# Up-weight adapter products as 64-row halves beside the gate's, in a decoder kernel on one core

## The chip, the cores and the metric

The kernel runs on one core of a Trainium2 chip. The metric is the device time of one execution in microseconds; a kernel's time is the median of its runs. A second record of one execution, taken by the hardware profiler, gives the rows below.

## What is computed

The reference is one decoder layer on 32 sequences of 64 tokens, 512 wide (2048 tokens in all), in float32. Three blocks follow one another, each with a layer norm ahead and a residual sum behind: a block with 4-bit weights and low-rank adapters, an autocorrelation block, and a routed low-rank expert block. Only the first one meets the change:

```python
def _lin_lora(x, W, A, B):
    base = jnp.einsum('bsh,oh->bso', x, W)
    lora = jnp.einsum('bsr,or->bso', jnp.einsum('bsh,rh->bsr', x, A), B)
    return base + lora
...
x1 = x + o
g = _lin_lora(x1, _dequant(codes_gu[0], scales_gu[0]), lora_A_h[4], lora_B_gu[0])
u = _lin_lora(x1, _dequant(codes_gu[1], scales_gu[1]), lora_A_h[5], lora_B_gu[1])
h = jax.nn.silu(g) * u
d = _lin_lora(h, _dequant(codes_down, scales_down), lora_A_down, lora_B_down)
return x1 + d
```

`_dequant` looks a code up in a table of 16 values and multiplies by a scale for each block of 64. The inner width of gate, up and down is 1792, that is 14 tiles of 128; the adapters have rank 16.

## The kernel before

**Weights.** The adapters are folded into the weights: for each tile of 128 x 512 weights (a *unit*) ScalarE evaluates pieces of the 16-value table from the codes (`act_pieces`, L339 and L343), VectorE joins them and multiplies by the scales (`dve_mix`), TensorE multiplies the unit's adapters `A` and `B` into a PSUM bank (`pe_lora`), and VectorE adds that bank to the unit (`dve_fold`, L508). Then ScalarE rounds the unit to float32r (`act_hi`, L518) and GpSimd subtracts (`pool_lo`, L525), so that each weight is a high part and a remainder. Products of activations and weights are done as three float32r matmuls (`three`, L674 to L676): high by high, and two cross terms.

**Groups.** The 14 inner tiles make 7 groups (g = 0 to 6) of two tiles each. A group has six units (`KINDS`): gate and up of its first tile (k = 0, 1), gate and up of its second (k = 2, 3), and down of both (k = 4, 5). In group g the four chunks (c = 0 to 3) of 512 tokens pass: gate and up products of both tiles (`pe_gate_up`, twelve matmuls each), SiLU on ScalarE, the product on VectorE, the split of h by ScalarE and GpSimd (`act_hhi`, `pool_hlo`, L790), and the down products of the chunk before (`pe_down`, six matmuls each), which VectorE adds to `acc` (L799). Meanwhile the units of group g + 1 are made: `group_units(g, c)` gives two units to each of the chunks 1, 2 and 3, gate and up of the first tile at c = 1, of the second at c = 2, down at c = 3. TensorE multiplies the first unit's adapters after the down products 0 and 1, and the second unit's after the gate of the second tile. The units of group 1 are made in the first pass (g = 0, c = 3) by four single calls `pe_lora(pe, ATT + PER)` to `ATT + PER + 3`, and its last two at g = 1, c = 0.

**The adapter product, from group 1 on.** `lh` holds A of gate (w = 0) and up (w = 1), `lft` holds B for one tile, 1024 columns: the first 512 (`CH`) for the gate, the others for the up unit. Both hold their 64 rows (rank 16 by four blocks of 128 columns) twice, in rows 0 to 63 and again in rows 64 to 127. `lh_r` is `lh` rounded to float32r and `lh_lo` its remainder. `lft_low` has zeros in its upper 64 rows and the rounded `lft` in its lower ones (`act_lft_hi`, L329, on ScalarE), so that `lft_r = lft - lft_low` (`pool_lft_lo`, L334, on GpSimd) is the rounded B in rows 0 to 63 and its remainder in rows 64 to 127. One matmul of `lh_r` with `lft_r` over 128 rows (L463) then gives the high A by the whole B, and one of `lh_lo` with it (L464) the remainder of A by the whole B. `lft_low` serves two B tiles in turn; before that the columns 0 to 895 of its lower rows held a rounded copy of `dn` (L306).

**Order.** Each engine's program is written out by hand; counting semaphores tie them. What matters here are the places of `act_lft_hi(2)` and `pool_lft_lo(2)`. In ScalarE's program, at the end of chunk 2 of the first pass:

```python
act_hhi(act, 0, c, 1)
if c == 2:
    act_lft_hi(act, 2)
    act_pieces(act, ATT + PER)
    act_lft_hi(act, 3)
```

The next entries, of chunk 3, are `act_x1` (L709), which copies a finished `x1` tile for TensorE's turn (`pe_x1_turn`, L700). In GpSimd's program, chunk 2 is `pool_hlo(0, 2, 0)`, `pool_hlo(0, 2, 1)`, `pool_lft_lo(2)`, `pool_lft_lo(3)`.

SyncE loads codes, scales and `lft`; a load of `lft` waits for `lora_ready` (`lft_load`), the count of finished adapter products. PSUM banks 6 and 7 hold the adapter products in turn. After the groups the other two blocks run as a pipeline over 16 tiles of 128 tokens; `by_sequence` (L905) multiplies two sequences there, 64 rows each.

Of the kernel before, what the change touches and what calls it, by code (L numbers as in the profile page):

```python
# [6 lines left out]
F32 = mybir.dt.float32  # L7
# [12 lines left out]
CH = 512  # L20
# [5 lines left out]
QB = 64  # L26
# [8 lines left out]
ATT = 4 * KT  # L35
NAT = ATT - KT
PER = 6
UNITS = ATT + PER * NG
GU = 2 * CH
# [52 lines left out]
def build(nc, x, ctx_in, codes, scale_nat, scale_rows, lora_attn_a, lora_attn_b,  # L92
# [3 lines left out]
    sem = lambda name: st.enter_context(nc.semaphore(name))  # L96
# [4 lines left out]
    def sb(name, shape, dt=F32, at=None):  # L101

        if at is not None:
            place["at"] = at
        start = -(-place["at"] // 32) * 32
        place["at"] = start + 4 * int(np.prod(shape[1:]))
        return nc.alloc_sbuf_tensor_at(name, shape, dt, offset=start)
# [23 lines left out]
    lft = sb("lft", [P, 2, GU])  # L131
    dn = sb("dn", [P, FF])
    lft_r = sb("lft_r", [P, 2, GU], F32R, at=lft_at)
    dn_r = sb("dn_r", [P, FF], F32R)
    lft_low = sb("lft_low", [P, GU], F32R)
    ldown_r = sb("ldown_r", [P, D], F32R)
    lh_r, lh_lo = sb("lh_r", [P, 2, P], F32R), sb("lh_lo", [P, 2, P], F32R)
# [76 lines left out]
    ps = st.enter_context(nc.psum_tensor("ps", [P, 8, CH], F32))  # L214
# [13 lines left out]
    lattn_in, dn_in = sem("lattn_in"), sem("dn_in")  # L228
    lora_hi, lora_lo = sem("lora_hi"), sem("lora_lo")
    lft_hi, lft_lo = sem("lft_hi"), sem("lft_lo")  # L230
    pieced, mixed, folded = sem("pieced"), sem("mixed"), sem("folded")
    att_folded, summed_in, kv_summed = sem("att_folded"), sem("summed_in"), sem("kv_summed")
    hi_done, lo_done, lora_ready = sem("hi_done"), sem("lo_done"), sem("lora_ready")
# [61 lines left out]
    LOW = slice(QB, P)  # L295
# [26 lines left out]
    def act_lft_hi(act, f):  # L322
        b = f % 2
        act.wait_ge(lft_in[b], 16 * (f // 2 + 1))
        if f == 2:
            act.wait_ge(lora_lo, 4)
        else:
            act.wait_ge(lft_lo, f - 2)
        nc.scalar.copy(lft_low[LOW], lft[LOW, b]).then_inc(lft_hi, 1)  # L329

    def pool_lft_lo(pool, f):
        b = f % 2
        pool.wait_ge(lft_hi, f - 1)
        nc.gpsimd.tensor_tensor(lft_r[:, b], lft[:, b], lft_low[:].bitcast(F32),  # L334
                                ALU.subtract).then_inc(lft_lo, 1)

# [91 lines left out]
    def dve_mix(dve, u):  # L428
# [6 lines left out]
        nc.vector.scalar_tensor_tensor(out=wt[:, b], in0=piece_d[:, b], scalar=SHIFT,  # L435
                                       in1=scale_sb[:, b], op0=ALU.add, op1=ALU.mult).then_inc(mixed, 1)

    def pe_lora(pe, u):

        g, k = divmod(u - ATT, PER)  # L440
        i, w = KINDS[k]
        f = 2 * g + i
        bank = ps[:, 6 + u % 2, :]
        if u < ATT + 2:
            pe.wait_ge(t_copied, 1)
        else:
            pe.wait_ge(folded, u - (ATT + 1))
        if g == 0:
            if w < 2:
                pe.wait_ge(lora_in, 32)  # L450
                pe.wait_ge(lft_in[i], 16)
                mm = nc.tensor.matmul(bank, lh[0:QB, w], lft[0:QB, i, w * CH:(w + 1) * CH],
                                      start=True, stop=True)
            else:
                pe.wait_ge(dn_in, 16)
                mm = nc.tensor.matmul(bank, dn[0:2 * R, f * P:(f + 1) * P], ldown[0:2 * R],
                                      start=True, stop=True)
        elif w < 2:
            if w == 0:
                pe.wait_ge(lora_lo, 4)  # L460
                pe.wait_ge(lft_lo, f - 1)
            cols = lft_r[:, i, w * CH:(w + 1) * CH]
            nc.tensor.matmul(bank, lh_r[:, w], cols, start=True, stop=False)  # L463
            mm = nc.tensor.matmul(bank, lh_lo[:, w], cols, start=False, stop=True)  # L464
        else:
            mm = nc.tensor.matmul(bank, dn_r[:, f * P:(f + 1) * P], ldown_r[:], start=True, stop=True)
        mm.then_inc(lora_ready, 1)
# [261 lines left out]
    def pe_gate_up(pe, g, gp, c, i, w):  # L729

        S = 4 * g + c
        chunk = slice(c * CH, (c + 1) * CH)
        if real(2 * S + (i - 1)):
            pe.wait_ge(silu_done if w == 0 else hmul_done, 2 * S + (i - 1))
        if c == 0:
            pe.wait_ge(lo_done, PER * g + (2 * i + w + 1))
        k = KINDS.index((i, w))
        for kt in range(KT):
            if g == 0 and (i, w) == (0, 0):
                pe.wait_ge(x1_lo, KT * c + kt + 1)  # L740
            col = slice(kt * P, (kt + 1) * P)
            mm = three(pe, ps[:, 2 * i + w, :], w_hi[gp][:, k, col],
                       w_lo[gp][:, k, col], x_hi[:, kt, chunk],
                       x_lo[:, kt, chunk], kt == 0, kt == KT - 1)
        mm.then_inc(gu, 1)
# [5 lines left out]
    def pe_down(pe, g, gp, c, s):  # L751

        S = 4 * g + c
        pe.wait_ge(hlo_done, 2 * S + 2)
        if c == 0:
            pe.wait_ge(lo_done, PER * g + PER)
        if g == 0 and c < NCH - 1:
            wait_for_bank(pe, DOWN, SUB * c + s)
        else:
            pe.wait_ge(added, 4 * S + (s - 1))  # L760
        tok = slice(s * P, (s + 1) * P)
        for i in range(2):
            mm = three(pe, ps[:, down_bank(g, c, s), :], h_hi[:, c % 2, i, tok], h_lo[:, c % 2, i, tok],
                       w_hi[gp][:, 4 + i], w_lo[gp][:, 4 + i], i == 0, i == 1)
        mm.then_inc(down, 1)
# [35 lines left out]
    def before(g, c):  # L801

        return (g, g % 2, c - 1) if c > 0 else (g - 1, 1 - g % 2, NCH - 1)

    def group_units(g, c):

        if g == 1 and c == 0:
            return [ATT + PER + 4, ATT + PER + 5]
        first = ATT + PER * (g + 1) + 2 * (c - 1)
        return [first, first + 1] if c > 0 and g < NG - 1 else []  # L810
# [142 lines left out]
    def pe_q(pe, t, b):  # L953
        pe.wait_ge(xq_done, t + 1)
        if t == 1:
            pe.wait_ge(hmul_done, 2 * NG * NCH)
        else:
            wait_for_last(pe, query if t > 0 else wide, QUERY, t)
        by_sequence(pe, q_bank(t), SPEC, xq[:, b]).then_inc(q_ready, 1)

    def pe_ku(pe, t, b, h):
        pe.wait_ge(ctx_in_s[b], 16 * h + 16)
        if t == 0:
            pe.wait_ge(const_in, 48)
            pe.wait_ge(folded, PER * NG)
        wait_for_last(pe, wide, FORWARD, t)
        by_sequence(pe, KW, KU, ctx[:, b]).then_inc(ku_ready, 1)
# [19 lines left out]
    def pe_corr(pe, t, b):  # L987

        pe.wait_ge(prod, t + 1)
        if t == 0:  # L990
            pe.wait_ge(hmul_done, 2 * NG * NCH - 1)
        wait_for_last(pe, misc, CORRELATION, t)
        for s in range(2):
            mm = nc.tensor.matmul(ps[s * L:(s + 1) * L, MISC], spec[:, INV, 0:L], pp[:, b, s], start=True, stop=True)
        mm.then_inc(corr_ready, 1)
# [7 lines left out]
    def pe_turn_corr(pe, t, b):  # L1003

        pe.wait_ge(corr_copied, t + 1)
        if real(t):
            pe.wait_ge(exp_done, t)
        for j in range(KT):
            ch = slice(j * P, (j + 1) * P)
            mm = nc.tensor.transpose(ps[:, CORR, ch], ct[:, b, ch], eye[:])  # L1010
        mm.then_inc(corr_turned, 1)
# [238 lines left out]
    with nc.Block() as block:  # L1250
# [490 lines left out]
        def _(pe):  # L1741
# [15 lines left out]
            for c in range(NCH):  # L1757
                nxt = SUB * (c + 1)
                pe_x1(pe, KT * c)
                if c == 1:  # L1760
                    pe_lora(pe, ATT + 4)
# [46 lines left out]
            for g in range(1, NG):  # L1808
                gp = g % 2
                for c in range(NCH):  # L1810
                    last = before(g, c)
                    units = group_units(g, c)
                    pe_gate_up(pe, g, gp, c, 0, 0)
                    if g == NG - 1 and 0 < c < 3:
                        pe_ku(pe, c - 1, c - 1, 0)
                    elif g == NG - 1 and c == 3:
                        pe_q(pe, 0, 0)
                    pe_gate_up(pe, g, gp, c, 0, 1)
                    pe_down(pe, *last, 0)
                    pe_down(pe, *last, 1)  # L1820
                    for u in units[:1]:
                        pe_lora(pe, u)
                    if g == NG - 1 and c == 3:
                        pe_corr(pe, 0, 0)
                    pe_gate_up(pe, g, gp, c, 1, 0)
                    if g == NG - 1 and c == 2:
                        pe_ku(pe, 2, 0, 1)
                    for u in units[1:]:
                        pe_lora(pe, u)
                    pe_down(pe, *last, 2)  # L1830
                    if g == NG - 1 and c == 3:
                        pe_turn_corr(pe, 0, 0)
                    pe_gate_up(pe, g, gp, c, 1, 1)
                    pe_down(pe, *last, 3)
# [112 lines left out]
```

## Time and profile before

| | |
|---|---|
| median of 3 runs | 791.57 us (791.4 to 792.13) |
| the profiled execution's own time | 791.86 us |
| its span, first to last instruction | 789.7 us |
| mean granted TensorE clock | 0.995 of 2.4 GHz |
| TensorE busy | 748.2 us (95%), 3262 matmuls |
| VectorE busy | 560.0 us (71%) |
| ScalarE busy | 421.7 us (53%) |
| GpSimd busy | 242.3 us (31%) |

The profiled execution is 2.2 us longer than its span, and the change is weighed against its own time. Matmuls overlap one another in the record, so a matmul's length says less than the step from its start to the next one's start.

### The profile page before, as it was taken

The numbers are of one execution on the slowest core, as the hardware profiler recorded it, in microseconds if no ns is written. First come the engines' busy times: TensorE is split into PE (matmuls) and PEld (weight loads), VectorE is DVE, ScalarE is ACT, GpSimd is POOL, SyncE is SP. The second block draws the span as 40 slices with busy tenths as digits, with TensorE's granted clock in tenths as the row PEclk, the third lists the DMA queues.
The fourth block names the chain that finished last, engine by engine and source line by source line (L and its number), as shares of the span: only waits on it lengthen the run. The fifth ranks groups of instructions, "written<-read, shape, count | busy, mean of one in ns | idle before, by whom it ended". The sixth has DMA issues, their size and how long they took to land.

```text
span 789.7 us, 10373 instructions
## 1 busy us (share of the span) xinstructions
PE 748.2 (95%) x3262; PEld 531.1 (67%) x3262; DVE 560.0 (71%) x1291; ACT 421.7 (53%) x759; POOL 242.3 (31%) x196
## 2 busy tenths in 40 slices
PE   3979999999999999999999999999999889999976
PEld 1335768787888888888888888888777434444443
DVE  5998776557898557728656763764236989999984
ACT  8794763564765345445525534542123467777652
POOL 0001121032345243234234234332111334444441
PEclk9999999999999999999999999999999999999999
DMA  7464220002314113202211220112052266666401
GB/s 211 153 228 159 61 73 1 1 15 80 107 62 126 41 32 89 80 27 81 81 40 41 81 94 14 58 36 75 1 133 67 67 161 161 161 161 164 110 34 41
DMA packets 31286, 67.27 MB, mean 85 GB/s; under 512 B 4800, under 2 KB 5184, under 8 KB 31232
## 3 DMA queue, kind: packets, MB, share of 16 engines
q1 hardware_dynamic: 31232, 66.60, 28.9%
q8 instruction: 27, 0.44, 0.2%
q14 instruction: 27, 0.22, 0.1%
HBM read 45.61 MB, written 4.19 MB: 63 GB/s over the span
## 4 chain that ended last, share of the span: by engine, by line
PE 67%; issue 12%; DVE 10%; POOL 8%; ACT 2%; DMA 1%; SPq 0%; POOLq 0%; DVEq 0%; ACTq 0%
PE ps L674 20%; PE ps L676 20%; PE ps L675 20%; POOL pn L1127 4%; POOL en L1076 2%; PE ps L645 1%; POOL pw L857 1%; PE ps L905 1%; DMA lb<-in_lora_attn_b 1%; DVE piece_c L390 1%; DVE piece_d L394 1%; PE ps L464 1%; PE ps L463 1%; PE ps L700 1%; DVE stats L535 1%
## 5 line engine op out<-in xcount | busy, mean ns | idle before, releaser
L674 PE MATMUL ps<-x_hi,w_hi 128*128 128x512 f32 x448 | 176.3, 394 | 0.2 <-POOL w_lo L525 0.2
L676 PE MATMUL ps<-x_hi,w_lo 128*128 128x512 f32 x448 | 174.7, 390 | 0.0
L675 PE MATMUL ps<-x_lo,w_hi 128*128 128x512 f32 x448 | 174.3, 389 | 0.0
L790 POOL TENSOR_TENSOR h_lo<-hf,h_hi 128x512 fp32r<-128x512 f32 x56 | 74.0, 1321 | 247.2 <-ACT h_hi L785 247.1
L799 DVE TENSOR_TENSOR acc<-acc,ps 128x512 f32<-128x512 f32 x112 | 76.5, 686 | 72.8 <-PE ps L676 72.8
L674 PEld LDWEIGHTS ps<-x_hi,w_hi 128*128 128x128 f32 x448 | 84.1, 188 | 21.7 <-issue 4.1
L778 DVE TENSOR_TENSOR hf<-hf,ps 128x512 f32<-128x512 f32 x56 | 38.4, 686 | 84.1 <-PE ps L676 84.1
L525 POOL TENSOR_TENSOR w_lo<-wt,w_hi 128x512 fp32r<-128x512 f32 x42 | 62.3, 1485 | 113.8 <-ACT w_hi L518 113.8
L676 PEld LDWEIGHTS ps<-x_hi,w_lo 128*128 128x128 f32 x448 | 84.1, 188 | 18.0
L675 PEld LDWEIGHTS ps<-x_lo,w_hi 128*128 128x128 f32 x448 | 84.2, 188 | 17.2
L772 ACT ACTIVATE hf<-ps 128x512 f32<-128x512 f32 x56 | 33.6, 599 | 107.5 <-PE ps L676 107.4
L674 PE MATMUL ps<-w_hi,h_hi 128*128 128x512 f32 x224 | 88.2, 394 | 1.5 <-DVE acc L725 1.4
L676 PE MATMUL ps<-w_hi,h_lo 128*128 128x512 f32 x224 | 87.5, 390 | 0.0
L675 PE MATMUL ps<-w_lo,h_hi 128*128 128x512 f32 x224 | 87.2, 389 | 0.0
L785 ACT CAST h_hi<-hf 128x512 fp32r<-128x512 f32 x56 | 34.8, 622 | 91.9 <-DVE hf L778 91.9
L518 ACT CAST w_hi<-wt 128x512 fp32r<-128x512 f32 x42 | 26.0, 622 | 61.3 <-DVE wt L508 59.9
L394 DVE SCALAR_TENSOR_TENSOR piece_d<-piece_d,piece_c 128x512 f32<-128x512 f32 (+1 forms) x45 | 53.7, 1192 | 4.7
L386 DVE SCALAR_TENSOR_TENSOR piece_a<-piece_a,piece_b 128x512 f32<-128x512 f32 (+1 forms) x45 | 47.0, 1044 | 9.7 <-ACT piece_a L339 9.7
L674 PEld LDWEIGHTS ps<-w_hi,h_hi 128*128 128x128 f32 x224 | 42.1, 188 | 13.7 <-issue 4.4
L390 DVE SCALAR_TENSOR_TENSOR piece_c<-piece_c,piece_a 128x512 f32<-128x512 f32 (+1 forms) x45 | 46.6, 1036 | 6.1 <-ACT piece_c L343 1.6
L676 PEld LDWEIGHTS ps<-w_hi,h_lo 128*128 128x128 f32 x224 | 42.0, 188 | 8.9
L675 PEld LDWEIGHTS ps<-w_lo,h_hi 128*128 128x128 f32 x224 | 42.1, 188 | 8.5
(155 smaller groups left out, 1321.0 us busy)
## 6 DMA issues: line engine op xcount, KB each, us to landing
codes_sb<-in_codes SPq DMA_DIRECT2D x40, 256.0 KB, 3.1
scale_sb<-in_scale_rows SPq DMA_DIRECT2D x80, 128.0 KB, 2.9
kc<-ku SPq DMA_DIRECT2D x64, 128.0 KB, 3.5
kx<-ku SPq DMA_DIRECT2D x32, 256.0 KB, 3.7
lft<-in_lora_ft SPq DMA_DIRECT2D x14, 512.0 KB, 4.5
acc<-in_x SPq DMA_DIRECT2D x4, 1024.0 KB, 8.2
ctx<-in_ctx SPq DMA_DIRECT2D x16, 256.0 KB, 5.5
out<-fin SPq DMA_DIRECT2D x16, 256.0 KB, 4.4
```

The costliest lines, as they stand in the source:

```text
L386: nc.vector.scalar_tensor_tensor(out=a, in0=a, scalar=KA, in1=b, op0=ALU.add, op1=ALU.min).then_inc(mixed, 1)
L390: nc.vector.scalar_tensor_tensor(out=c, in0=c, scalar=-SHIFT, in1=a, op0=ALU.add, op1=ALU.min).then_inc(mixed, 1)
L394: nc.vector.scalar_tensor_tensor(out=d, in0=d, scalar=KD, in1=c, op0=ALU.add, op1=ALU.max).then_inc(mixed, 1)
L525: nc.gpsimd.tensor_tensor(w_lo[g % 2][:, k], wt[:, u % 2], w_hi[g % 2][:, k].bitcast(F32), ALU.subtract).then_inc(lo_done, 1)
L674: nc.tensor.matmul(bank, hi, rhs_hi, start=start, stop=False)
L675: nc.tensor.matmul(bank, hi, rhs_lo, start=False, stop=False)
L676: return nc.tensor.matmul(bank, lo, rhs_hi, start=False, stop=stop)
L772: nc.scalar.activation(hf[:, i], ps[:, 2 * i], ACT.Silu).then_inc(silu_done, 1)
L778: nc.vector.tensor_tensor(hf[:, i], hf[:, i], ps[:, 2 * i + 1], ALU.mult).then_inc(hmul_done, 1)
L785: nc.scalar.copy(h_hi[:, c % 2, i], hf[:, i]).then_inc(hhi_done, 1)
L790: nc.gpsimd.tensor_tensor(h_lo[:, c % 2, i], hf[:, i], h_hi[:, c % 2, i].bitcast(F32), ALU.subtract).then_inc(hlo_done, 1)
L799: nc.vector.tensor_tensor(tile, tile, ps[:, down_bank(g, c, s)], ALU.add).then_inc(added, 1)
```

## The change

The up unit's half of `lft_low` is filled the other way round: the rounded B goes to its rows 0 to 63 (columns 512 to 1023), so that in `lft_r` the up columns have the remainder in rows 0 to 63 and the rounded B in rows 64 to 127. ScalarE's one copy of 64 x 1024 becomes two of 64 x 512. The lower rows of those columns must be zero first: GpSimd clears `lft_low[:, CH:GU]` once, ahead of the first use, and ScalarE waits for that (`low_cleared`). The product with A's remainder then takes only the 64 rows that hold the rounded B, rows 0 to 63 for the gate and 64 to 127 for the up unit (`pe_lora_low`); the product of the two remainders is left out. At c = 1 and 2 of the groups 1 to 5 both units' products are issued together at the first unit's place (`pe_lora_two`): two matmuls of 128 rows, then the two of 64 rows, into banks 6 and 7. The four single calls of group 1's units keep their places and use the 64-row product.

```diff
--- before.py
+++ after.py
@@ -228,6 +228,7 @@
     lattn_in, dn_in = sem("lattn_in"), sem("dn_in")
     lora_hi, lora_lo = sem("lora_hi"), sem("lora_lo")
     lft_hi, lft_lo = sem("lft_hi"), sem("lft_lo")
+    low_cleared = sem("low_cleared")
     pieced, mixed, folded = sem("pieced"), sem("mixed"), sem("folded")
     att_folded, summed_in, kv_summed = sem("att_folded"), sem("summed_in"), sem("kv_summed")
     hi_done, lo_done, lora_ready = sem("hi_done"), sem("lo_done"), sem("lora_ready")
@@ -324,13 +325,18 @@
         act.wait_ge(lft_in[b], 16 * (f // 2 + 1))
         if f == 2:
             act.wait_ge(lora_lo, 4)
+            act.wait_ge(low_cleared, 1)
         else:
             act.wait_ge(lft_lo, f - 2)
-        nc.scalar.copy(lft_low[LOW], lft[LOW, b]).then_inc(lft_hi, 1)
+        nc.scalar.copy(lft_low[LOW, 0:CH], lft[LOW, b, 0:CH]).then_inc(lft_hi, 1)
+        nc.scalar.copy(lft_low[0:QB, CH:GU], lft[0:QB, b, CH:GU]).then_inc(lft_hi, 1)
 
     def pool_lft_lo(pool, f):
         b = f % 2
-        pool.wait_ge(lft_hi, f - 1)
+        if f == 2:
+            pool.wait_ge(lora_lo, 4)
+            nc.gpsimd.memset(lft_low[:, CH:GU].bitcast(F32), 0.0).then_inc(low_cleared, 1)
+        pool.wait_ge(lft_hi, 2 * (f - 1))
         nc.gpsimd.tensor_tensor(lft_r[:, b], lft[:, b], lft_low[:].bitcast(F32),
                                 ALU.subtract).then_inc(lft_lo, 1)
 
@@ -434,6 +440,25 @@
         dve.wait_ge(mixed, MIX * r + 3)
         nc.vector.scalar_tensor_tensor(out=wt[:, b], in0=piece_d[:, b], scalar=SHIFT,
                                        in1=scale_sb[:, b], op0=ALU.add, op1=ALU.mult).then_inc(mixed, 1)
+
+    def pe_lora_low(bank, i, w):
+
+        rows = slice(w * QB, (w + 1) * QB)
+        return nc.tensor.matmul(bank, lh_lo[rows, w], lft_r[rows, i, w * CH:(w + 1) * CH],
+                                start=False, stop=True)
+
+    def pe_lora_two(pe, u):
+
+        g, k = divmod(u - ATT, PER)
+        i = k // 2
+        pe.wait_ge(folded, u - ATT)
+        pe.wait_ge(lora_lo, 4)
+        pe.wait_ge(lft_lo, 2 * g + i - 1)
+        for w in range(2):
+            nc.tensor.matmul(ps[:, 6 + w], lh_r[:, w], lft_r[:, i, w * CH:(w + 1) * CH],
+                             start=True, stop=False)
+        for w in range(2):
+            pe_lora_low(ps[:, 6 + w], i, w).then_inc(lora_ready, 1)
 
     def pe_lora(pe, u):
 
@@ -459,9 +484,8 @@
             if w == 0:
                 pe.wait_ge(lora_lo, 4)
                 pe.wait_ge(lft_lo, f - 1)
-            cols = lft_r[:, i, w * CH:(w + 1) * CH]
-            nc.tensor.matmul(bank, lh_r[:, w], cols, start=True, stop=False)
-            mm = nc.tensor.matmul(bank, lh_lo[:, w], cols, start=False, stop=True)
+            nc.tensor.matmul(bank, lh_r[:, w], lft_r[:, i, w * CH:(w + 1) * CH], start=True, stop=False)
+            mm = pe_lora_low(bank, i, w)
         else:
             mm = nc.tensor.matmul(bank, dn_r[:, f * P:(f + 1) * P], ldown_r[:], start=True, stop=True)
         mm.then_inc(lora_ready, 1)
@@ -1818,14 +1842,16 @@
                     pe_gate_up(pe, g, gp, c, 0, 1)
                     pe_down(pe, *last, 0)
                     pe_down(pe, *last, 1)
-                    for u in units[:1]:
+                    if c in (1, 2) and units:
+                        pe_lora_two(pe, units[0])
+                    for u in units[:1] * (c not in (1, 2)):
                         pe_lora(pe, u)
                     if g == NG - 1 and c == 3:
                         pe_corr(pe, 0, 0)
                     pe_gate_up(pe, g, gp, c, 1, 0)
                     if g == NG - 1 and c == 2:
                         pe_ku(pe, 2, 0, 1)
-                    for u in units[1:]:
+                    for u in units[1:] * (c not in (1, 2)):
                         pe_lora(pe, u)
                     pe_down(pe, *last, 2)
                     if g == NG - 1 and c == 3:
```

## Rows read from the trace of the kernel before

**Rows 1.** The page's chain of waits, by engine: share of the span.
```profile
PE 67%; issue 12%; DVE 10%; POOL 8%; ACT 2%; DMA 1%; SPq 0%; POOLq 0%; DVEq 0%; ACTq 0%
```

**Rows 2.** Windows: stretch, length, busy us of each engine, TensorE clock, DMA.
```profile
61.00:65.00 4.00, 4.00 (x7) 1.68 (x7) 3.66 (x4) 0.72 (x2) 0.00 (x0) 0.57 0.07 25
170.00:186.00 16.00, 14.27 (x70) 11.40 (x70) 13.91 (x17) 11.14 (x20) 4.67 (x3) 1.00 0.20 67
186.00:560.00 374.00, 373.91 (x1645) 308.41 (x1643) 243.16 (x304) 177.73 (x303) 138.95 (x90) 1.00 0.20 64
```

**Rows 3.** Groups by line and form: the remainder products.
```profile
L464 PE MATMUL ps<-lft_r,lh_lo 128*128 128x512 f32 x24 | 9.5, 396 | 0.0
```

**Rows 4.** Timeline of TensorE, a unit in group 2: start, length, line.
```profile
294.62 0.39 PE L463 MATMUL ps<-lft_r,lh_r 128*128 128x512 f32 x1
294.85 0.40 PE L464 MATMUL ps<-lft_r,lh_lo 128*128 128x512 f32 x1
295.08 0.39 PE L674 MATMUL ps<-x_hi,w_hi 128*128 128x512 f32 x1
```

**Rows 5.** Timeline of TensorE around 64-row matmuls of two sequences.
```profile
559.71 0.39 PE L675 MATMUL ps<-x_lo,w_hi 128*128 128x512 f32 x1
559.93 0.39 PE L676 MATMUL ps<-x_hi,w_lo 128*128 128x512 f32 x1
560.25 1.13 PE L905 MATMUL ps<-ctx,spec 64*128 64x512 f32 x4
561.31 0.50 PE L674 MATMUL ps<-x_hi,w_hi 128*128 128x512 f32 x1
561.64 0.39 PE L675 MATMUL ps<-x_lo,w_hi 128*128 128x512 f32 x1
```

**Rows 6.** Timeline of TensorE, fp32 from 128 rows to 64 rows.
```profile
65.65 4.03 PE L645 MATMUL ps<-w,wt_odd 128*128 128x512 f32 x9
...
68.65 1.02 PE L645 MATMUL ps<-w,wt_odd 128*128 128x512 f32 x2
69.60 1.98 PE L452 MATMUL ps<-lft,lh 64*128 64x512 f32 x4
```

**Rows 7.** Timeline of TensorE, fp32 to fp32r at 128 rows.
```profile
177.75 0.27 PE L700 MATMUL ps<-eye,x1f 128*128 128x128 f32 x1
177.78 0.48 PE L463 MATMUL ps<-lft_r,lh_r 128*128 128x512 f32 x1
178.10 0.40 PE L464 MATMUL ps<-lft_r,lh_lo 128*128 128x512 f32 x1
```

**Rows 8.** Timeline of ScalarE around the first two copies.
```profile
168.50 1.05 ACT L329 CAST lft_low<-lft 64x1024 fp32r<-64x1024 f32 x1
...
172.47 1.05 ACT L329 CAST lft_low<-lft 64x1024 fp32r<-64x1024 f32 x1
173.55 1.08 ACT L709 COPY x1f<-ps 128x512 f32<-128x512 f32 x2
```

**Rows 9.** Timeline of GpSimd in the same stretch.
```profile
168.56 1.29 POOL L790 TENSOR_TENSOR h_lo<-hf,h_hi 128x512 fp32r<-128x512 f32 x1 [6.40 <-ACT h_hi L785]
169.81 2.41 POOL L334 TENSOR_TENSOR lft_r<-lft,lft_low 128x1024 fp32r<-128x1024 f32 x1
```

**Rows 10.** Timeline of GpSimd at the start: clearing lft_low.
```profile
0.77 0.95 POOL L1314 MEMSET lft_low<- 128x1024 f32 x1
```

**Rows 11.** Timeline of TensorE: two places where it waits.
```profile
173.44 0.39 PE L676 MATMUL ps<-x_hi,mt_lo 128*128 128x512 f32 x1
174.19 0.66 PE L700 MATMUL ps<-eye,x1f 128*128 128x128 f32 x4 [0.36 <-ACT x1f L709]
...
183.06 0.47 PE L674 MATMUL ps<-w_hi,h_hi 128*128 128x512 f32 x1 [1.37 <-DVE acc L725]
```

**Rows 12.** Timeline of VectorE: the first fold of group 1.
```profile
178.60 0.69 DVE L508 TENSOR_TENSOR wt<-wt,ps 128x512 f32<-128x512 f32 x1 [0.65 <-PE ps L464]
```

**Rows 13.** Timeline of TensorE after its longest wait.
```profile
59.88 1.23 PE L614 MATMUL ps<-eye,xhat 128*128 128x128 f32 x8 [3.81 <-DVE x_lo L630]
```

## The prediction

> **What bounds the kernel now.** I read the page first, its chain of waits: TensorE holds 67% of the chain that ends last [rows 1], so a nanosecond on TensorE's stream counts unless the stream waits for somebody. Where it waits is read from the windows view. From 186 to 560 us TensorE is busy 373.91 of 374 us; in the 16 us ahead of that it lacks 1.73 us [rows 2]. So in the five middle groups, where ten of the twelve gate/up pairs are multiplied, nothing but TensorE's own stream sets the pace, and VectorE, ScalarE and GpSimd have slack. Only about 170 to 186 us, where the first copies of `lft_low` and the first remainder products lie, is another engine's queue on the path. The other views are timelines of single engines around the places that the diff touches.
>
> **TensorE: the instructions.** The list of groups by line shows 24 remainder products (L464), each of 128 rows [rows 3]; 24 first products (L463) stand before them. The change removes none. It makes the 24 remainder products 64 rows deep and puts 20 of them in ten pairs that can run in both halves of the array at once; the four of group 1 (issued at g = 0, c = 3) stay single, but are 64 rows deep too.
>
> The price now: a matmul of the stream starts 0.227 to 0.233 us after the one before it (294.62, 294.85, 295.08) [rows 4]. A unit of two costs 0.47 us, a pair 0.95 us.
>
> What a 64-row matmul costs between 128-row ones is shown by L905 in the last group [rows 5], four fp32 records of two sequences' halves. Three things stand there. First, the halves do overlap: the four take 1.13 us, where four of the same shape on one half (L452) take 1.98 [rows 6]; their unrounded starts in the records lie 6 to 7 ns apart. Second, the way in: L676 at 559.93, L905 at 560.25, a step of 0.319 instead of 0.227, so +0.092; and the first record is then longer, because its weights are not loaded ahead. How much is seen in rows 6: fp32 steps are 0.429 there (seven between the L645 at 65.65 and that at 68.65), one record lasts 0.59 (4.03 less eight steps), so four L452 should take 1.88 and take 1.98: +0.10. Third, the way out: L905's last record ends at 561.38 and so begins at 560.79, L674 begins at 561.31, a step of 0.519 instead of 0.429, +0.090; and the matmul after L674 comes 0.335 behind it instead of 0.227, +0.108 [rows 5]. (Third decimals are those of the unrounded records.)
>
> That could be a price of fp32 beside fp32r and not of 64 rows. Two rows speak against it. L645 to L452 is fp32 on both sides and only the row count changes: the last L645 begins at 69.08, the next start is due at 69.51, and L452 starts at 69.60 [rows 6]. And L700 to L463 changes fp32 to fp32r at 128 rows on both sides: from the last L700 (177.75) to L464 (178.10) it is 0.35, where a step of 0.11 (128 columns) and one of 0.23 make 0.34, so nothing [rows 7]. I take the price as one of the row count: 0.092 + 0.105 in, 0.090 + 0.108 out, 0.395 us for each excursion. The Trainium skill, page "TensorEngine Tiling (Array Packing)", section Tiling Modes, says that changing the tiling mode drains the engine; that puts the same price on the mode and would charge the four single products too, which leaves the sum as the rows make it.
>
> A single unit: two matmuls as before, plus an excursion, 0.395, less 0.014 because the 0.23 steps beside L463 fall away: +0.381. A pair: first products 0.232 and 0.231, step in 0.319, second half 0.007, then 0.415 to the next matmul (0.227 + 0.105 + 0.090 - 0.007), then 0.335: 1.539 over the six steps that now take 1.854 with 0.454 of ordinary steps between the two units. 1.539 + 0.454 - 1.854 = +0.139. The overlap saves 0.225 and the excursion costs more. Ten pairs: **+1.39 us**; four singles: **+1.52 us**. Bounds: without any price for the change of rows the pairs save 10 x 0.225 = 2.25 us and the singles cost nothing; without overlap the pairs cost 10 x 0.22 = 2.2 us more. I stay at the rows, since the 64-row shape, the neighbours (L674 to L676) and the full clock are those of the change.
>
> **ScalarE and GpSimd: the clearing.** `act_lft_hi(2)` now waits for `low_cleared`, and the memset that raises it stands in GpSimd's queue behind `pool_hlo(0, 2, 1)`. Today ScalarE starts that copy at 168.50 (L329), takes 1.05, then runs the five pieces of unit ATT + 6, the second copy at 172.47, and at 173.55 the two `x1f` copies (L709) [rows 8]. GpSimd works on h_lo from 168.56 to 169.85 [rows 9]. So the memset can begin only at 169.81, where L334 begins now. The one memset of such a tile, 128x1024, took 0.95 us [rows 10]; half the columns I put at 0.5 (bounds 0 and 0.95). With 0.1 for the signal, ScalarE starts copying at 170.4 and not at 168.50: **1.9 us late**. The split copies cost nothing more: two 512-column copies in a row take 1.08 us (L709) against 1.05 for the one; were they 0.62 each with no overlap, 0.2 more. The second copy needs L334 done: copies end at 171.5, L334 takes 2.41, 174.0, and ScalarE is there at 174.4, so no second wait.
>
> Behind ScalarE's wait stand the pieces, the second copy and both `x1f` copies, and TensorE waits for the first of these: it has its last product of `pe_x1` at 173.44 and begins the turn (L700) at 174.19, 0.36 us idle for L709 [rows 11]. There is no cover: the whole 1.9 us goes to TensorE, whose idle time becomes 2.3 us. **+1.92 us** (bounds 1.4 and 2.5).
>
> What is late next: the down product at 183.06 waited 1.37 us for VectorE's L725 [rows 11], and VectorE's chain to that began with the fold at 178.60, which had waited 0.65 us for L464 [rows 12]. L464 ends 1.92 + 0.19 (the way in) later, so that wait ends 2.11 later, while TensorE comes 1.92 + 0.38 later. The first single unit's way out is thus swallowed: **-0.19 us**. After that no wait is left to absorb anything [rows 2].
>
> **What costs nothing.** Ten later sets of copies on ScalarE and the later folds: the middle groups' TensorE does not wait for them; if it did, they would cost at most 10 x 0.2 us. The first unit's fold waits for the third matmul of the pair and not the second, about 0.4 us later; the second unit's products move ahead of twelve matmuls, so its fold can come 2.5 us sooner and SyncE's `lft` loads, which wait for `lora_ready`, too. Both lie in slack. The pair's wait for both banks is for a fold of 16 us earlier.
>
> **Sum.** 1.92 - 0.19 + 3 x 0.381 (1.14) + 0.381 (the first single, of which the 0.19 was taken) + 1.39 = 4.64 us on the profiled execution's 791.86: 796.5. The median of the three runs is 0.3 lower, so I forecast **796.2 us**.
>
> **Rivals.**
> A. The forecast: both costs.
> B. The clock also falls. TensorE idled 3.81 us before 59.88 [rows 13], and from 61 to 65 us its mean granted clock was 0.57 [rows 2]: 3.4 us at 1.2 instead of 2.4 GHz, which costs 1.7 us. After 1.37 us idle at 183.06 it stayed at 1.00 in the row from 170 to 186 us [rows 2]. A stall of 2.3 us lies between the two. Time: 797.9.
> C. The halves wait for one another in fp32r: 2.2 us more, 798.4. Against it: rows 5.
> D. The clearing is hidden (the memset gets ahead, or `x1f` is late for another reason): only TensorE's 2.91 - 0.19 = 2.72 is left, 794.3. Against it: GpSimd's order, and that ScalarE's row has no idle time from 168.50 to the x1f copies [rows 8].
> E. The change does what it is named for: two halves for one matmul's time and no price around them. -2.25 + 1.92 = -0.3, 791.3, no change that can be told. The Trainium skill, page "TensorE: Matmul & The Clock Gate", section Part 3 on packing small matmuls, counts a pack as one matmul and about 4 ns for each further tile, which is this case. For it: the 6 to 7 ns between L905's halves. Against it: the +0.09 and +0.10 on either side.
> F. The other side: E's saving without ScalarE's delay, -2.25, 789.3. The saving decides only where that delay is under 0.67 us, that is, if the memset ended by 169.1, before h_lo is done.
>
> **How the numbers follow.** A 0.58, B 0.17, C 0.05, D 0.08, E 0.09, F 0.03. Slower by over 0.2% (1.6 us, about what a measurement here can tell): A to D, 0.88. Within: E, 0.09. Faster: F, 0.03. The range holds A, B and D: 794.0 (D with the memset's and the switch's uncertainty) to 798.4 (B with a memset of 0.95); C lies at its edge, E and F outside.
>
> **What would show it.** L700 near 176.1 with some 2.3 us idle for L709; a memset between h_lo and L334 on GpSimd; ScalarE waiting 1.9 us for it; the step into a 64-row product 0.32 and, two matmuls on, 0.33 in all 14 places; the paired halves 7 ns apart; the wait before the down product near 1.2 us. Wrong if the step into the fp32r halves is 0.23 (then E), or if ScalarE's first copy still starts near 168.5 (then D or F).

## Result and profile after

The changed kernel takes 799.79 us (median of 4 runs, 797.24 to 801.35) against 791.85 (4 runs); the ratio is 1.0093, 95% interval [1.0075, 1.0111]: 7.4 us slower (5.9 to 8.8). Measured again (experiment 5) it is 797.9 us and 1.0071 [1.0059, 1.0084]: 5.6 us slower (4.7 to 6.7). The forecast was 796.2 with a range to 798.4; the first median lies beyond that range, the second inside. Two executions far outside the others, one of 1266.65 us of experiment 7's kernel at a mean clock of 0.563 and one of 1924.05 us of the kernel before, are left out of the ratios.

The page of the changed kernel, span and chain of waits by engine:

```profile
span 797.5 us, 10386 instructions
...
PE 69%; issue 11%; DVE 8%; POOL 8%; ACT 2%; DMA 1%; SPq 0%; POOLq 0%; DVEq 0%; ACTq 0%
```

TensorE holds a larger share of a chain that is 7.8 us longer. Where it grew is read from TensorE's timeline of the changed kernel (start, length, line). The row of the same place in the kernel before stands in [rows 7, 11]; L698 to L700 here are L674 to L676 there, L724 is L700, L487 (L458 in a pair) and L447 are L463 and L464.

```profile
175.13 0.39 PE L700 MATMUL ps<-x_hi,mt_lo 128*128 128x512 f32 x1
177.94 0.66 PE L724 MATMUL ps<-eye,x1f 128*128 128x128 f32 x4 [2.42 <-ACT x1f L733]
...
179.65 0.63 PE L699 MATMUL ps<-x_lo,mt_hi 128*128 128x512 f32 x1
180.07 0.63 PE L700 MATMUL ps<-x_hi,mt_lo 128*128 128x512 f32 x1
...
183.12 0.47 PE L487 MATMUL ps<-lft_r,lh_r 128*128 128x512 f32 x1
183.53 0.49 PE L447 MATMUL ps<-lft_r,lh_lo 64*128 64x512 f32 x1
...
188.58 0.47 PE L698 MATMUL ps<-w_hi,h_hi 128*128 128x512 f32 x1 [1.13 <-DVE acc L749]
...
622.01 1.13 PE L929 MATMUL ps<-xq,spec 64*128 64x512 f32 x4 [0.51 <-DVE hf L802]
```

The last of these in the kernel before, the first product of the next block:

```profile
613.97 1.13 PE L905 MATMUL ps<-xq,spec 64*128 64x512 f32 x4 [0.51 <-DVE hf L778]
```

Place by place, after less before, this splits the 7.8 us of the span. At the last product before the turn it is 175.13 - 173.44 = 1.69, *before anything of the change reaches TensorE*. At the turn 177.94 - 174.19 = 3.75: the stall, +2.06. At the first adapter product 183.12 - 177.78 = 5.34: +1.59, and the matmuls in between have 0.43 from start to start (179.65, 180.07) where the kernel before has 0.23: the clock. At the down product 188.58 - 183.06 = 5.52: +0.18: the first single product costs 0.42 (from there to the last turn ahead of the down product it is 186.85 - 183.12 = 3.73, before 181.09 - 177.78 = 3.31), and the wait that shrank from 1.37 to 1.13 gives 0.24 back. At the next block 622.01 - 613.97 = 8.04: +2.52, three single products and ten pairs. The last 170 us give 0.2 back.

The clock is seen in the windows view (stretch, length, busy time of each engine, granted TensorE clock, DMA):

```profile
40.00:70.00 30.00, 25.00 (x54) 11.58 (x55) 24.94 (x24) 20.57 (x25) 0.00 (x0) 0.83 0.55 194
150.00:174.00 24.00, 23.38 (x115) 19.44 (x116) 10.39 (x16) 10.34 (x20) 3.61 (x4) 1.00 0.01 2
174.00:190.00 16.00, 12.44 (x51) 9.34 (x50) 12.11 (x14) 10.14 (x19) 4.58 (x2) 0.89 0.21 59
190.00:560.00 370.00, 370.00 (x1617) 300.01 (x1616) 243.43 (x304) 177.66 (x312) 137.36 (x89) 1.00 0.21 65
```

From 174 to 190 us the mean is 0.89, where rows 2 have 1.00: 16 x 0.11 / 0.5 = 3.5 us at 1.2 instead of 2.4 GHz, behind the stall. From 40 to 70 us it is 0.83, ahead of everything that was changed; whether that belongs to the change is a question for the experiments. From 190 to 560 us TensorE is busy all the time, as before [rows 2].

The queues that make the stall, ScalarE first and then GpSimd, in the changed kernel (the kernel before: [rows 8, 9]):

```profile
169.55 0.62 ACT L809 CAST h_hi<-hf 128x512 fp32r<-128x512 f32 x1 [4.27 <-DVE hf L802]
172.10 0.62 ACT L331 CAST lft_low<-lft 64x512 fp32r<-64x512 f32 x1 [1.94 <-POOL lft_low L338]
172.75 0.62 ACT L332 CAST lft_low<-lft 64x512 fp32r<-64x512 f32 x1
173.27 0.62 ACT L345 ACTIVATE piece_b<-codes_sb 128x512 f32<-128x512 int32 x1
...
177.31 1.06 ACT L733 COPY x1f<-ps 128x512 f32<-128x512 f32 x2
```
```profile
170.24 1.29 POOL L814 TENSOR_TENSOR h_lo<-hf,h_hi 128x512 fp32r<-128x512 f32 x1 [6.38 <-ACT h_hi L809]
171.47 0.53 POOL L338 MEMSET lft_low<- 128x512 f32 x1
```

The memset comes directly behind h_lo, takes 0.53 us, and ScalarE waits 1.94 us for it; x1f is copied at 177.31, and TensorE turns it at 177.94.

A pair in group 2 of the changed kernel, TensorE's timeline (the kernel before: [rows 4]):

```profile
301.06 0.40 PE L700 MATMUL ps<-w_hi,h_lo 128*128 128x512 f32 x1
301.30 0.62 PE L458 MATMUL ps<-lft_r,lh_r 128*128 128x512 f32 x2
301.84 0.50 PE L447 MATMUL ps<-lft_r,lh_lo 64*128 64x512 f32 x2
302.28 0.50 PE L698 MATMUL ps<-x_hi,w_hi 128*128 128x512 f32 x1
302.61 0.40 PE L699 MATMUL ps<-x_lo,w_hi 128*128 128x512 f32 x1
```

The two 64-row products together take 0.50 us, no longer than one: they overlap, 3 to 4 ns apart in the unrounded records. But the step into them is 0.318, the next matmul comes 0.428 behind the second of them and the one after that 0.335 later, where the stream has 0.227. The weight loads (engine PEld) show where a part of that goes:

```profile
301.84 0.18 PEld L447 LDWEIGHTS ps<-lft_r,lh_lo 64*128 64x128 f32 x2 [0.35 <-issue]
302.27 0.19 PEld L698 LDWEIGHTS ps<-x_hi,w_hi 128*128 128x128 f32 x1 [0.25 <-issue]
302.38 0.19 PEld L699 LDWEIGHTS ps<-x_lo,w_hi 128*128 128x128 f32 x1
```

L699's weights are loaded from 302.38, 0.23 ahead of its matmul at 302.61; those of the halves and of the L698 behind them start only with their own matmuls, at 301.84 and 302.27, and these matmuls take 0.50 in place of 0.40.

### The profile page after: what moved, and what is told of

It is laid out like the page before. It is cut to its first block, busy times and chain, and to the rows that moved or that the text cites. A ratio compares the mean times of both kernels' runs of the same rounds, so it can differ in the third digit from the quotient of the medians.

```text
span 797.5 us, 10386 instructions
## 1 busy us (share of the span) xinstructions
PE 755.0 (95%) x3262; PEld 530.4 (67%) x3262; DVE 560.6 (70%) x1291; ACT 421.8 (53%) x771; POOL 242.9 (30%) x197
## 4 chain that ended last, share of the span: by engine, by line
PE 69%; issue 11%; DVE 8%; POOL 8%; ACT 2%; DMA 1%; SPq 0%; POOLq 0%; DVEq 0%; ACTq 0%
PE ps L698 20%; PE ps L700 20%; PE ps L699 19%; POOL pn L1151 4%; PE ps L669 3%; POOL en L1100 2%; POOL pw L881 1%; PE ps L929 1%; PE ps L447 1%; PE ps L724 1%; DMA lb<-in_lora_attn_b 1%; DVE stats L559 1%; PE ps L638 1%; PE ps L458 1%; DVE piece_d L400 1%
## 5 line engine op out<-in xcount | busy, mean ns | idle before, releaser
L698 PE MATMUL ps<-x_hi,w_hi 128*128 128x512 f32 x448 | 177.6, 396 | 0.2 <-POOL w_lo L549 0.2
L700 PE MATMUL ps<-x_hi,w_lo 128*128 128x512 f32 x448 | 174.8, 390 | 0.0
L699 PE MATMUL ps<-x_lo,w_hi 128*128 128x512 f32 x448 | 174.5, 389 | 0.0
L698 PEld LDWEIGHTS ps<-x_hi,w_hi 128*128 128x128 f32 x448 | 84.1, 188 | 24.5 <-issue 7.3
L700 PEld LDWEIGHTS ps<-x_hi,w_lo 128*128 128x128 f32 x448 | 84.1, 188 | 18.0
L699 PEld LDWEIGHTS ps<-x_lo,w_hi 128*128 128x128 f32 x448 | 84.2, 188 | 16.8
L698 PE MATMUL ps<-w_hi,h_hi 128*128 128x512 f32 x224 | 88.0, 393 | 1.1 <-DVE acc L749 1.1
L700 PE MATMUL ps<-w_hi,h_lo 128*128 128x512 f32 x224 | 87.4, 390 | 0.0
L699 PE MATMUL ps<-w_lo,h_hi 128*128 128x512 f32 x224 | 87.2, 389 | 0.0
L400 DVE SCALAR_TENSOR_TENSOR piece_d<-piece_d,piece_c 128x512 f32<-128x512 f32 (+1 forms) x45 | 50.5, 1123 | 4.7
L698 PEld LDWEIGHTS ps<-w_hi,h_hi 128*128 128x128 f32 x224 | 42.1, 188 | 13.1 <-issue 3.8
L700 PEld LDWEIGHTS ps<-w_hi,h_lo 128*128 128x128 f32 x224 | 42.0, 188 | 8.8
L699 PEld LDWEIGHTS ps<-w_lo,h_hi 128*128 128x128 f32 x224 | 42.1, 188 | 8.5
```

What stands on the lines that cost most here:

```text
L400: nc.vector.scalar_tensor_tensor(out=d, in0=d, scalar=KD, in1=c, op0=ALU.add, op1=ALU.max).then_inc(mixed, 1)
L698: nc.tensor.matmul(bank, hi, rhs_hi, start=start, stop=False)
L699: nc.tensor.matmul(bank, hi, rhs_lo, start=False, stop=False)
L700: return nc.tensor.matmul(bank, lo, rhs_hi, start=False, stop=stop)
```

## Experiments

All ratios are to the kernel before on the same chip, with 95% intervals; its medians there were 792.65 us (first four kernels) and 792.06 (last four). Microseconds are the ratio less one, times that median.

**1. The clearing alone.** The changed kernel with the 128-row products, each unit at its place of before:

```diff
-            mm = pe_lora_low(bank, i, w)
+            mm = nc.tensor.matmul(bank, lh_lo[:, w], cols, start=False, stop=True)
...
-                    if c in (1, 2) and units:
-                        pe_lora_two(pe, units[0])
```

> The clearing, the exchange and the split copies alone; the remainder products are 128 rows deep and stand where they stood. Theory (the memset behind h_lo stalls ScalarE and through it TensorE, and the idle time can lower the clock for one stretch): TensorE idle near 2.4 us before the turn of x1, steps of 0.23 around all remainder products; against the kernel before +2.1 us where the clock stays up and +3.8 us where it falls once, so 793.9 to 795.6. Rival 1 (the stall is swallowed by later waits): within 0.5 us of the kernel before. Rival 2 (the loss is all in the 64-row products): the same, within 0.5 us.

Measured: 1.0038 [1.0023, 1.0053], +3.0 us. TensorE's timeline of that kernel at the turn and behind it, and its windows row:

```profile
176.84 0.66 PE L725 MATMUL ps<-eye,x1f 128*128 128x128 f32 x4 [2.43 <-ACT x1f L734]
...
177.56 0.49 PE L700 MATMUL ps<-x_lo,mt_hi 128*128 128x512 f32 x1
177.86 0.63 PE L701 MATMUL ps<-x_hi,mt_lo 128*128 128x512 f32 x1
```
```profile
170.00:190.00 20.00, 16.19 (x72) 12.84 (x71) 13.39 (x16) 12.55 (x23) 6.02 (x4) 0.91 0.17 53
```

The same idle time, and the clock falls behind it, without any 64-row product. Both rivals fall: the stall is not swallowed, and it is not the products alone that cost. The two prices read above make 2.06 + 1.59 = 3.65; the interval, 1.8 to 4.2, holds that and does not fix the size closer.

**2. The whole change with an early clearing.** The memset goes ahead of `pool_hlo(0, 2, 0)`, where GpSimd has nothing to do (it ran at 147.73 us):

```diff
                 elif c == 2:
+                    pool.wait_ge(lora_lo, 4)
+                    nc.gpsimd.memset(lft_low[:, CH:GU].bitcast(F32), 0.0).then_inc(low_cleared, 1)
                     pool_hlo(pool, 0, c, 0)
```

> The whole change, but the memset ahead of the first h_lo of chunk 2, in some 20 us in which GpSimd is idle. Theory: ScalarE waits for nothing, no stall, no fall of the clock behind it; what is left is the price of 64 rows, ten pairs at +0.14 and four singles at +0.38 less 0.19: +2.7 us, 794.6. Rival 1 (the change loses by the stall and the clock alone, the halves pay): -2.2 us, 789.6. Rival 2 (the two early stretches at half clock that the changed kernel's profile has near 42 and 60 us come from the change and not from chance): they are there again and the time is 796 to 797.

Measured: 1.0037 [1.0022, 1.0051], +2.9 us. Its TensorE rows at the turn, at the down product and at the next block, and its windows:

```profile
174.47 0.66 PE L721 MATMUL ps<-eye,x1f 128*128 128x128 f32 x4 [0.52 <-ACT x1f L730]
...
183.55 0.47 PE L695 MATMUL ps<-w_hi,h_hi 128*128 128x512 f32 x1 [1.16 <-DVE acc L746]
...
617.01 1.13 PE L926 MATMUL ps<-xq,spec 64*128 64x512 f32 x4 [0.51 <-DVE hf L799]
```
```profile
40.00:70.00 30.00, 24.62 (x64) 11.02 (x62) 26.75 (x26) 22.16 (x28) 0.00 (x0) 0.94 0.58 199
170.00:190.00 20.00, 18.33 (x86) 14.14 (x84) 14.97 (x19) 12.89 (x25) 6.42 (x3) 1.00 0.17 53
```

The stall is 0.52, against 0.36 before, the clock stays at 1.00, and from the down product to the next block it takes 617.01 - 183.55 = 433.46 us against 613.97 - 183.06 = 430.91: +2.55 for three single products and ten pairs. The 0.16 left of the stall is the split copy, 0.09 for each of the two (172.10 to 173.27 in the changed kernel, 1.17 where one copy had 1.08). So the halves do not pay, stall or no stall. Experiments 1 and 2 together make 3.0 + 2.9 = 5.9, against 5.6 for the whole change in experiment 5.

**3. The stall filled.** Eight matmuls into the free bank 6 ahead of the turn; what they compute is used nowhere:

```diff
                 pe_x1(pe, KT * c + 1)
+                if c == 3:
+                    pe.wait_ge(folded, PER)
+                    for k in range(8):
+                        nc.tensor.matmul(ps[:, 6], mt_hi[:, 0, 0:P], x_hi[:, 0, 0:CH], start=True, stop=True)
                 pe_x1_turn(pe, KT * c)
```

> The whole change with eight matmuls of 128x512 into the free bank 6 put into TensorE's stall before the turn of x1; their result is overwritten and used nowhere. Theory (the idle 2.4 us lowers the clock): the turn begins as late as in the changed kernel, but no stretch at half clock follows; 1.7 us less than the changed kernel in the same state of the early part, +4.7 us on the kernel before, 796.5. Rival (the clock fell for another reason, as the early stretches did): the stretch at half clock stays, 798.2.

Measured: 1.0066 [1.0049, 1.0083], +5.2 us. Its TensorE timeline and windows:

```profile
175.58 1.97 PE L1790 MATMUL ps<-x_hi,mt_hi 128*128 128x512 f32 x8
178.18 0.66 PE L724 MATMUL ps<-eye,x1f 128*128 128x128 f32 x4 [0.63 <-ACT x1f L733]
```
```profile
170.00:190.00 20.00, 18.21 (x86) 14.31 (x85) 14.15 (x17) 12.97 (x24) 6.93 (x4) 1.00 0.18 53
```

The turn is as late as ever, but with 0.63 us of idle time in place of 2.42 the clock stays up. That this idle time lowers it here is shown, by two kernels that differ in nothing else; by how much the median gains is not, since the interval holds both +4.7 and the changed kernel's +5.6.

**4. All remainder products single**, with the early clearing:

```diff
-                    if c in (1, 2) and units:
-                        pe_lora_two(pe, units[0])
-                    for u in units[:1] * (c not in (1, 2)):
+                    for u in units[:1]:
                         pe_lora(pe, u)
```

> The early memset, and all 24 remainder products 64 rows deep but none side by side: the units stand where they stood before. Theory (each change between 128 and 64 rows costs about 0.2 us each way, whatever is computed): 24 x 0.38 - 0.19 = +8.9 us on the kernel before, 800.8, and 6.2 us more than the kernel with the early memset and ten pairs. Rival (64 rows cost nothing in themselves): +0, 791.9, and 2.2 us more than the pairs.

Measured: 1.0107 [1.0090, 1.0124], +8.5 us, where the price of the rows says 8.9. A single in TensorE's timeline, and the first product of the next block:

```profile
248.53 0.50 PE L444 MATMUL ps<-lft_r,lh_lo 64*128 64x512 f32 x1
248.96 0.50 PE L695 MATMUL ps<-x_hi,w_hi 128*128 128x512 f32 x1
249.30 0.40 PE L696 MATMUL ps<-x_lo,w_hi 128*128 128x512 f32 x1
...
625.36 1.13 PE L926 MATMUL ps<-xq,spec 64*128 64x512 f32 x4 [0.51 <-DVE hf L799]
```

From its down product (185.42) to there it is 439.94 us against 430.91: +9.03 for 23 singles, 0.39 each. The rival, that 64 rows cost nothing, falls. Its windows from 40 to 70 us have 0.83 again.

**5. The changed kernel again**, unaltered.

> The changed kernel again, unaltered, on the same chip as the kernel before. Theory: 4.7 us for the stall and the 64-row products in every run, 1.7 us more in the runs in which the clock falls behind the stall, and the two early half-clock stretches near 42 and 60 us are chance that the kernel before has as well: +4.7 to +6.4 us, and a profile in which the early part may be as the kernel before has it. Rival (the early stretches belong to the changed kernel): +7.8 us again, with both stretches.

Measured: 1.0071 [1.0059, 1.0084], 797.9 us (6 runs). Its windows:

```profile
40.00:70.00 30.00, 24.34 (x63) 11.01 (x61) 26.74 (x26) 22.21 (x27) 0.00 (x0) 0.94 0.57 198
170.00:190.00 20.00, 16.41 (x71) 12.74 (x70) 13.42 (x16) 12.56 (x23) 5.79 (x4) 0.91 0.16 53
```

From 40 to 70 us the clock is what the kernel before has in its profile, 0.94. The fall behind the stall is there again. So the early stretches of the first profile are not in every execution of the changed kernel; the fall behind the stall is, in three profiles of three that have 2.4 us idle there (this, the first, experiment 1).

**6. The pairs together, at 128 rows**, in the kernel before:

```diff
+        for w in range(2):
+            nc.tensor.matmul(ps[:, 6 + w], lh_r[:, w], lft_r[:, i, w * CH:(w + 1) * CH],
+                             start=True, stop=False)
+        for w in range(2):
+            nc.tensor.matmul(ps[:, 6 + w], lh_lo[:, w], lft_r[:, i, w * CH:(w + 1) * CH],
+                             start=False, stop=True).then_inc(lora_ready, 1)
```

> The kernel before with the ten pairs issued together at the first unit's place, all products 128 rows deep; no exchange, no clearing. Theory (the place is free, since nobody waits for TensorE's adapter products in the middle groups): steps of 0.23 throughout, +0, within 0.5 us of the kernel before. Rival (the second unit's earlier products or the later gate cost something): +1 us or more, with new idle time on TensorE between 190 and 560 us.

Measured: 0.9992 [0.9978, 1.0005], no difference. The place costs nothing. Its early windows row shows an early program that is the kernel before's, with more of the low clock than that one's profile has:

```profile
40.00:70.00 30.00, 24.81 (x58) 11.42 (x56) 26.21 (x25) 21.74 (x26) 0.00 (x0) 0.89 0.55 191
```

**7. Both halves on the same rows**: pairs and singles of 64 rows, all on rows 0 to 63, neither exchange nor clearing:

```diff
-            nc.tensor.matmul(ps[:, 6 + w], lh_lo[:, w], lft_r[:, i, w * CH:(w + 1) * CH],
+            nc.tensor.matmul(ps[:, 6 + w], lh_lo[0:QB, w], lft_r[0:QB, i, w * CH:(w + 1) * CH],
```

> 64-row remainder products in ten pairs and four singles as in the change, but all of them on rows 0 to 63, so that none can run beside another; no exchange and no clearing are needed. Theory (the halves overlap, and that saves one step of 0.22 a pair): ten pairs at +0.36 and four singles at +0.38 less 0.19, +4.9 us, 2.2 us more than the kernel with the early memset at +2.7. Rival (the overlap saves nothing): +2.7 us like that one.

Measured: 1.0058 [1.0037, 1.0079], +4.6 us. Its pair, TensorE's timeline:

```profile
295.97 0.62 PE L446 MATMUL ps<-lft_r,lh_r 128*128 128x512 f32 x2
296.52 0.73 PE L449 MATMUL ps<-lft_r,lh_lo 64*128 64x512 f32 x2
297.18 0.49 PE L688 MATMUL ps<-x_hi,w_hi 128*128 128x512 f32 x1
297.51 0.39 PE L689 MATMUL ps<-x_lo,w_hi 128*128 128x512 f32 x1
```

The two products take 0.73 us in place of 0.50, and from the first of them to L688 it is 0.66 and not 0.44 (301.84 to 302.28 above). The overlap saves 0.22 a pair, all that a half can save, and the way in and out stays.

**8. The two waits of the kernel before taken away.** Nothing of the change; ScalarE's second copy goes behind the x1f copies, VectorE's mix of the second unit behind the additions of x1:

```diff
                     act_pieces(act, ATT + PER)
-                    act_lft_hi(act, 3)
...
                 elif c == 3:
+                    act_lft_hi(act, 3)
                     act_pieces(act, ATT + PER + 1)
...
                     dve_fold(dve, ATT + PER)
-                    dve_mix(dve, ATT + PER + 1)
...
                 dve_x1_add(dve, KT * c + 3)
+                if c == 3:
+                    dve_mix(dve, ATT + PER + 1)
```

> The kernel before with nothing of the change; the second copy into lft_low goes behind the x1f copies on ScalarE, and the mix of the second unit of group 1 behind the four additions of x1 on VectorE. Theory (the two waits of TensorE near 174 and 181 us, 0.36 and 1.37 us idle, are set by these two queues alone): both go, -1.7 us, 790.1 where the kernel before has 791.9. Rival (the wait moves to the next thing in VectorE's queue): -0.4 us or nothing.

Measured: 0.9977 [0.9966, 0.9988], 790.75 us, 1.8 us faster than the kernel before. Its windows:

```profile
170.00:190.00 20.00, 20.00 (x98) 16.52 (x97) 13.02 (x19) 15.05 (x26) 7.36 (x4) 1.00 0.15 40
```

TensorE no longer waits there at all. This version beats both kernels, by the waits next to the change and not by the change.

## Why the prediction was wrong

**The 64-row products: right in mechanism and size.** Predicted 0.319 in, 0.415 and 0.335 out, +2.53 for three singles and ten pairs; measured 0.318, 0.428 and 0.335, and +2.52 and +2.55 in two kernels. Rows of fp32 matmuls of another block had carried the price over to fp32r. Experiments 4 and 7 show both halves of the account: a single product costs 0.39 (forecast 0.381), and the overlap saves 0.22 a pair. The drain that the Trainium skill's page "TensorEngine Tiling (Array Packing)", section Tiling Modes, ties to a change of tiling mode agrees with the singles of experiment 4, which pay although nothing runs beside them. The 4 ns a tile of the Trainium skill's page "TensorE: Matmul & The Clock Gate", section Part 3, agrees with the 3 to 4 ns between the halves; it is the cost inside a pack, and here the cost lay around it.

**The stall: right in place and mechanism, a little small.** The copy started at 172.10, which is 170.41 on the clock of the kernel before (less 1.69); forecast 170.4. But "the split copies cost nothing more" was wrong: the two copies cost 0.09 more each, so the stall is 2.06 and not 1.92. The wait that should shrink by 0.19 shrank by 0.24.

**The clock: the step that failed.** The sum priced TensorE's new idle time at its length alone, with the clock left at full speed; it put both costs with a steady clock at 0.58 and the same with a fall of the clock (rival B) at 0.17. It had two rows, idle 3.81 us with a fall and 1.37 without, and let a stall of 2.3 lie between them as if a fall were the exception. Three profiles out of three with 2.42 or 2.43 us idle have it, and the filled stall has none. It cost 1.59 us (predicted price 1.7). The other runs fit: of fourteen with the stall unfilled (the changed kernel twice, experiment 1) none has a mean clock over 0.995, and every kernel without it, the filled one too, has a run of 0.997 to 0.999.

The trace of the kernel before held a third row, in the pipeline behind the groups, where TensorE waits more often, that the forecast did not use: a fall at 1.70 us of idle time.

```profile
641.81 2.08 PE L905 MATMUL ps<-ctx,spec 64*128 64x512 f32 x4 [1.70 <-DMA ctx<-in_ctx]
640.00:645.00 5.00, 3.30 (x9) 0.99 (x10) 5.00 (x23) 1.60 (x2) 3.25 (x4) 0.66 0.81 187
```

Falls at 1.70 and 3.81 us and none at 1.37 spoke for a fall at 2.3 rather than against it. But no chance near 1 follows either, as the length of the idle time alone does not decide: in experiment 7's kernel the clock stayed up behind 3.33 us.

```profile
61.12 1.23 PE L628 MATMUL ps<-eye,xhat 128*128 128x128 f32 x8 [3.33 <-DVE x_lo L644]
61.00:65.00 4.00, 3.88 (x15) 2.25 (x16) 3.79 (x4) 1.17 (x2) 0.00 (x0) 1.00 0.09 33
```

B's time was 797.9, and so is the repeated median; that they agree to the decimal is luck, since the kernel before stood 0.5 higher in that measurement and the step was 5.6 and not B's 6.3. The forecast's own step, 4.6, lies only just outside the repeated interval (4.7 to 6.7): it is the traces, more than the medians, that tell the two apart.

**The early part: not weighed at all.** The fall behind the stall alone would have left the time inside the range; the first median went beyond it by a term that the sum had at nothing. TensorE waits near 42 and 60 us, 1.50 and 3.81 us in the kernel before, 2.11 and 3.33 in the first profile of the change, and how often the clock falls there differs even between the two profiles of the changed kernel: from 40 to 70 us the mean is 0.94 in the kernel before, the repeated change and experiments 2 and 7, 0.89 in experiments 1, 6 and 8, 0.83 in the first profile of the change and in experiments 3 and 4. The fall near 42 us is not the clearing's: experiments 6 and 7, which clear nothing, have it too (0.88 from 36 to 50 us, 1.00 in the kernel before). But 0.83 was seen only among the six profiles of kernels with the clearing; the kernel before has runs with a mean clock of 0.991 (up to 794.46 us), as experiment 4's profile with 0.83 has, so it probably gets there too, which no profile shows. In the first profile the early part is 1.69 us. It is probably why the first four runs came out at 7.4 us and the next six at 5.6, which is argued and not shown: of the other runs only the mean granted clock is known (0.989 in three of the first four, 0.991 to 0.995 in the six), not where it fell. What is left of the first profile without the early part and the last 170 us, 2.06 + 1.59 + 0.18 + 2.52 = 6.35, lies in both intervals (5.9 to 8.8 and 4.7 to 6.7). The three runs of the kernel before that the forecast had lie within 0.7 us; later ones reach from 790.4 to 794.5.

## What to carry to other kernels

Price the way into and out of a 64-row matmul, not the matmul: 0.39 us an excursion against 0.22 saved by each matmul that runs beside another, so a single pair between 128-row matmuls loses, and by these numbers two such pairs in one excursion would be the least to break even (an estimate, 2 x 0.22 = 0.44; not run). When a clearing or any new wait is put in front of a busy engine's copy, look at what stands behind that copy in its queue: here a 0.53 us memset, itself behind a 1.29 us subtraction on GpSimd, cost TensorE 2 us and then its clock. And price a new idle stretch on TensorE at its length, with a stretch of low clock behind it (1.59 us here) as a case of its own and not as the exception.

## What the runs showed of the hardware that was not expected

- The granted clock fell to half after 2.42 us of idle time in the middle of an otherwise full TensorE stream (three profiles), and did not after 0.63 us (experiment 3) or 1.37 [rows 11]. Elsewhere it fell at 1.70 us (kernel before, 641.81) and did not after 3.33 (experiment 7, 61.12), so the length alone does not tell.
- The same early program gave mean clocks of 0.83, 0.89 and 0.94 between 40 and 70 us, and its last product ahead of the turn came at 173.44 and 175.13 us in the kernel before (0.94) and the first profile of the change (0.83); a difference of 1.7 us between two single profiles can lie outside the edit.
- A GpSimd memset of 128x512 took 0.53 us against 0.95 for 128x1024 [rows 10], a little over half for half the columns.
